# The first two attention iterations: values before queries, an earlier turn of the next probabilities, and weight pieces moved from the first iterations to the last

### Which function is being tuned?

```python
# x: (4, 256, 512); 32 heads, 8 key groups, D = 128, 4 heads to a group
h = layernorm(x)
q = h @ Wq.T                                   # 32 heads of 128
kc, vc = h @ Wk_down.T, h @ Wv_down.T          # latents, 32 to a group each
lat = concat([kc, vc], -1) per group, flattened
k_cmp, v_cmp = split(lat, 2)
k, v = k_cmp @ Wk_up.T, v_cmp @ Wv_up.T        # 8 groups of 128
attn = softmax(causal(q @ k.T / sqrt(D)))
x = x + layernorm((attn @ v) @ Wo.T)
h = layernorm(x)
# shared expert of 512 and 16 routed experts of 128, the best two of them for each token
x = x + layernorm(shared(h) + sum(top2 combine * expert(h)))
```

### Which lines change?

TensorE, iterations 0 and 1: `values(i + 2)` goes ahead of `queries(i + 2)`, and the next `turn_probs` ahead of `turn_queries(i + 2)`. In the other iterations TensorE's order is the same, only written differently. VectorE takes `v_low` before `o_low`, ScalarE `v_high` before `q_out`. In all iterations ScalarE copies the turned queries after one of the late weight pieces, where it was after all of them. `KEPT_BACK` moves pieces: by the sizes of the pieces the iterations took 4, 4, 4, 4, 4, 4, 3, 4 of them, and now take 3, 3, 4, 4, 4, 4, 4, 5.

```diff
+KEPT_BACK = [1] + [2] * (NG - 2) + [1]
...
+            turn_probs(0)
             for i in range(NG):
                 before, behind = PROJECTED[i]
-                turn_probs(i)
                 if i < 2:
                     late_keys(2 * i + 4)
...
                 attend(i)
+                if i < 2:
+
+                    values(i + 2)
+                    queries(i + 2)
+                    turn_probs(i + 1)
+                    turn_queries(i + 2)
+                    continue
                 if i + 2 < NG:
                     queries(i + 2)
-                if i < 2:
-                    values(i + 2)
                 for g in behind:
                     project(g, (2, 3) if g in before else range(HPG))
                 if i + 2 < NG:
                     turn_queries(i + 2)
+                if i + 1 < NG:
+                    turn_probs(i + 1)
...
-                todo = pieces_to(TO_CUT[i]) - n_cut[0] - (i >= NG - 2)
+                todo = pieces_to(TO_CUT[i]) - n_cut[0] - KEPT_BACK[i]
                 pT_low(i)
                 if i + 1 < NG:
                     row_max(i + 1)
-                cut(min(2, todo))
+                cut(2)
                 if i + 1 < NG:
                     normalise_probs(i + 1)
-                o_low(i)
                 if i < 2:
                     v_low(i + 2)
-                cut(todo - min(2, todo))
+                o_low(i)
+                cut(todo - 2)
...
-                todo = pieces_to(TO_CUT[i]) - n_cut[0] - (i >= NG - 2)
+                todo = pieces_to(TO_CUT[i]) - n_cut[0] - KEPT_BACK[i]
                 pT_high(i)
                 if i < 2:
                     late_k_out(2 * i + 4)
-                cut(min(2, todo))
+                cut(2)
                 if i + 1 < NG:
                     exponentials(i + 1)
                 o_high(i)
+                if i < 2:
+
+                    v_high(i + 2)
                 if i + 2 < NG:
                     q_out(i + 2)
-                if i < 2:
-                    v_high(i + 2)
-                cut(todo - min(2, todo))
+                cut(1)
                 if i + 2 < NG:
                     q_turn_out(i + 2)
+                cut(todo - 3)
```

### What does the profiler show before the change?

The page is one execution under the profiler, slowest core; times in us unless marked ns, Lnnn a source line. Parts: engine busy times, 40 slices in busy tenths (PEclk is TensorE's granted clock), DMA queues, the critical chain, the costliest instruction groups (busy, mean ns, idle before and its releaser), DMA issues.

```text
span 158.3 us, 2597 instructions; the slowest of 8 cores (157.5 to 158.3 us)
## 1 busy us (share of the span) xinstructions
PE 148.9 (94%) x882; PEld 129.0 (82%) x882; DVE 135.8 (86%) x319; ACT 114.9 (73%) x213; POOL 3.6 (2%) x12
## 2 busy tenths in 40 slices
PE   6879999999999999999999999999999999999970
PEld 6679999898888688888888888887877888888870
DVE  1866744899898999989899898998899999999864
ACT  3165865989798989888897986963765898777600
POOL 1300000000000000000000000011000000000001
PEclk9999999999999999999999999999999999999999
DMA  6999999999999999997786748473699499970001
GB/s 142 149 380 276 331 327 325 337 329 333 344 331 323 333 335 298 232 261 224 228 224 132 248 132 215 132 203 116 159 235 324 150 259 290 315 234 32 0 0 66
DMA packets 6636, 36.83 MB, mean 233 GB/s; under 512 B 864, under 2 KB 1248, under 8 KB 3040
## 3 DMA queue, kind: packets, MB, share of 16 engines
q1 hardware_dynamic: 6480, 36.54, 76.4%
q10 hardware_dynamic: 144, 0.13, 0.2%
HBM read 36.41 MB, written 0.26 MB: 232 GB/s over the span
## 4 chain that ended last, share of the span: by engine, by line
PE 78%; DMA 9%; DVE 6%; ACT 2%; SPq 1%; issue 1%; DVEq 0%; ACTq 0%
DMA raw<-w_q 9%; PE psS L322 6%; PE psS L326 6%; PE psS L323 6%; PE psQ L323 5%; PE psQ L326 5%; PE psQ L322 5%; PE psS L446 4%; PE psW L322 4%; PE psW L323 4%; PE psW L326 3%; DVE cut_lo L609 3%; PE psS L445 3%; PE psX L359 2%; PE psQ L359 2%; PE psX L384 2%
## 5 line engine op out<-in xcount | busy, mean ns | idle before, releaser
L609 DVE TENSOR_TENSOR cut_lo<-raw,cut_hi 128x1024 fp32r<-128x1024 f32 (+1 forms) x66 | 76.2, 1186 | 6.8 <-ACT cut_hi L856 6.6
L856 ACT ACTIVATE cut_hi<-raw 128x1024 fp32r<-128x1024 f32 (+1 forms) x66 | 64.8, 1031 | 1.6 <-DMA raw<-w_lat 1.5
L922 ACT ACTIVATE probs<-probs,nmax 128x128 f32<-128x128 f32 (+1 forms) x32 | 14.2, 445 | 3.4 <-DVE nmax L675 3.3
L322 PE MATMUL psS<-cut_hi,xT_hi 128*128 128x512 f32 x40 | 16.1, 402 | 0.1
L323 PE MATMUL psS<-cut_lo,xT_hi 128*128 128x512 f32 x40 | 15.8, 394 | 0.0
L326 PE MATMUL psS<-cut_hi,xT_lo 128*128 128x512 f32 x40 | 15.5, 396 | 0.0
L322 PE MATMUL psW<-cut_hi,o_hi 128*128 128x512 f32 x32 | 13.2, 411 | 0.4 <-issue 0.4
L323 PE MATMUL psW<-cut_lo,o_hi 128*128 128x512 f32 x32 | 12.6, 394 | 0.0
L338 PE MATMUL psX<-ident 128*128 128x128 f32 x66 | 9.6, 311 | 1.6 <-POOL ident L300 1.6
L856 ACT ACTIVATE hid_hi<-psT 128x256 fp32r<-128x256 f32 x10 | 3.8, 384 | 9.7 <-PE psT L569 9.7
L338 PEld LDWEIGHTS psX<-ident 128*128 128x128 f32 x66 | 9.3, 226 | 1.7 <-POOL ident L300 1.6
(11 more groups left out here) (184 smaller groups left out, 328.8 us busy)
## 6 DMA issues: line engine op xcount, KB each, us to landing
raw<-w_gu SPq DMA_DIRECT2D x10, 1024.0 KB, 6.7
raw<-w_q SPq DMA_DIRECT2D x8, 1024.0 KB, 16.7
raw<-w_o SPq DMA_DIRECT2D x8, 1024.0 KB, 12.1
raw<-w_dn SPq DMA_DIRECT2D x10, 512.0 KB, 4.7
raw<-w_lat SPq DMA_DIRECT2D x2, 512.0 KB, 8.8
raw<-w_k SPq DMA_DIRECT2D x1, 1024.0 KB, 11.5
raw<-w_v SPq DMA_DIRECT2D x1, 1024.0 KB, 19.2
x_own<-x SPq DMA_DIRECT2D x1, 256.0 KB, 3.3
```

Of the source, the lines that this page charges most:

```text
L322: nc.tensor.matmul(dst, hi_l, hi_r, start=start and n == 0, stop=False)
L609: nc.vector.tensor_tensor(cut_piece(cut_lo, c, q), raw_piece(c, q), fp(cut_piece(cut_hi, c, q)), ALU.subtract).then_inc(cut_done, 1)
L856: return nc.scalar.activation(dst, src, ACT.Copy)
L922: nc.scalar.activation(p, p, ACT.Exp, bias=nmax[:, i:i + 1], accum_out=rsum[:, i:i + 1]).then_inc(exp_done, 1)
```

### What were the times without the change?

| what | value |
|---|---|
| profiled execution, own time | 160.15 us |
| its span, slowest core (8 cores: 157.5 to 158.3) | 158.3 us |
| TensorE matmul / weight load busy | 148.9 us (94%) / 129.0 us (82%) |
| VectorE busy | 135.8 us (86%) |
| ScalarE busy | 114.9 us (73%) |
| granted TensorE clock, 8 cores | 0.993 to 1.000 |
| weight pieces through VectorE / ScalarE | 66, 76.2 us / 66, 64.8 us |
| first matmul of attend(0), (1), (2), (3) | at 35.26, 45.15, 55.02, 64.04 us |
| first matmul of attend(6), (7) | at 91.10, 98.58 us |
| `keep_warm` after the last projection | from 103.87 us |

### What did the forecast say?

TensorE was taken to bound the loop from iteration 2 on, with VectorE ending last at its end. -1.2 + 1.77 + 0.2 gave about +0.8 us at the statistics, taken as +0.7: 160.3 us, between 159.1 and 160.9.

### Did it help?

The edit cost 0.75% of the run time.

The kernel after the change takes 160.77 us (median of 6 runs, 160.52 to 161.62), the kernel before 159.63 us (6 runs, 159.32 to 159.77). The ratio is 1.0075 with a 95% interval of 1.0051 to 1.0099: slower by 1.1 us. Times and ratios are those of fast runs, but the trace of the experiment called copy back was taken in a slow one (164.52 us), whose lag lies mainly in one core, ahead of attend(0) and in its first step.

What follows compares the result with a forecast made beforehand.

Steps and rivals of the forecast that it cites:

- The gain at the front: First two iterations: removing two TensorE waits and their slower restarts gains 1.2 us, with 1.7 us as ceiling.
- two waits of TensorE: Iterations 0 and 1: scores wait 0.56 us for the turned queries' copy, the first projection 0.37 us for the values' low part.
- the second half: First projection's wait, 0.37 us: goes away because the values are finished before the queries.
- The price of the two pieces at the end: Iterations 6 and 7: one more 1.18 us piece each on VectorE costs 0.59 and 1.18 us, together 1.77 us.
- The copy in iterations 2 to 5: ScalarE's copy between two pieces may set VectorE back by 0.3 us more, never regained; 0.2 us in the sum.
- Behind the statistics: After VectorE's statistics of the projection: everything follows them one for one, since the same pieces are done as before.
- The sum: At the statistics: -1.2 + 1.77 + 0.2 = about +0.8 us, taken as +0.7 us at the end.
- The strongest way to the other side: Whole 1.7 us regained, VectorE's waits in iterations 2 to 6 absorb iteration 6's piece: -0.5 us, 159.1 us; faster 0.24.

Runs made afterwards that it cites:

- copy back: The changed kernel with ScalarE's copy of the turned queries behind all pieces again in iterations 2 to 5; ratio 1.0026 to the kernel before.

### Why was the prediction right, and where it was not?

Times here are read from the first matmul of the attend of group 0, called attend(0), to VectorE's first statistics of the projection (`BATCH_NORM_STATS2`), which took 69.05 us before and 70.31 us after; a piece is a weight piece of 1,024 columns. The main cause: at the end of the attention the statistics wait for VectorE, which in the kernel after the change shows no idle time from the end of iteration 5 on, and the change made that list end later, by two things. First, ScalarE now copies the turned queries between two weight pieces in iterations 2 to 5. VectorE gets the second piece later and runs behind TensorE for the rest of the loop. With that copy put back behind the pieces, and all else of the change kept, the way from attend(0) to the statistics fell from 70.31 to 69.47 us: 0.84 us of the measured 1.26. It costs so much only together with the moved pieces: with these put back as well, it cost 0.31 us (69.72 against 69.41 us). Second, two pieces of 1.14 us left the first two iterations for the last two. Done alone on the kernel before, that saved 1.03 us in front and cost 1.50 us behind, +0.5 us in all (69.56 against 69.05 us). The third part, the new order of values, queries and turned probabilities, hardly gains or loses beside moved pieces: with it the kernel that has its copy put back is at 69.47 us, without it at 69.56 us. The three add up: 0.84 + 0.51 - 0.09 = 1.26 us.

**The gain at the front.** The forecast was 1.2 us, from two waits of TensorE, 0.56 and 0.37 us, with their slower restarts; measured are 1.10 us. The size was right. The reason was right in half: fewer pieces ahead of the copy remove the first wait, as moving the pieces alone shows (that step falls from 9.89 to 9.08 us). But the prediction gave the second half to the values ahead of the queries. The new order as a whole does remove the wait at the first projection, which stays at 0.37 us with the pieces moved alone. Yet it brings another: between the queries and their turning now stand only the turned probabilities, and the turning waits for the copy to `q_sb`, twice 0.3 us in the waits of the weight loads of the kernel after:

```profile
PEld psX L385 <- ACT q_sb L864: 0.6, 2, 0.3
```

With the pieces and the later copies put back where they were, the rest of the change even loses: it took 69.41 us against 69.05, since VectorE is then late with the low part of the probabilities, and TensorE waits 0.43 and 0.46 us for it. Whether the order alone does this is not shown, because in that kernel the copy of the turned queries stands between two pieces in the first two iterations too, and VectorE waits 0.21 us behind it in each.

**The price of the two pieces at the end.** The forecast was 0.59 us for the piece more in iteration 6, which falls into a wait of VectorE, and 1.18 us for the one in iteration 7, together 1.77 us; the pieces moved alone cost 1.50 us, as the way from attend(7) to the statistics grew from 5.73 to 7.23 us. The mechanism held: the first fell partly into VectorE's 0.59 us of idle time and cost 0.46 us (`pT_lo`, the low part of the turned probabilities, starts 0.88 us before attend(6) and 0.36 us before attend(7) in the kernel before, 0.90 us before and 0.09 us after them with the pieces moved alone, so from the one `pT_lo` to the other it takes 7.48 + 0.88 - 0.36 = 8.00 us and 7.47 + 0.90 + 0.09 = 8.46 us). The second cost 7.23 - 0.09 - 5.73 - 0.36 = 1.05 us, somewhat less than the 1.14 us at which subtractions follow each other. With one piece taken from in front of the statistics they came 1.14 us sooner.

The Trainium skill, in VectorE: DVE Perf Modes, under The TRN2 errata, gives (N + 151) / 0.96 ns for a float32 `tensor_tensor` of N columns, from which 1.22 us is the estimate for a piece of 1,024 columns. This agrees with the rows of a single piece, 1.22 and 1.23 us; in the rows of two or three the next starts after 1.14 us (3 in 3.49 us), and that is what a piece more costs.

**The copy in iterations 2 to 5.** This was the step that failed by its size: "may set VectorE back by 0.3 us more", with 0.2 us in the sum and no working behind it, where 0.84 us were measured. VectorE waits hardly more in iteration 5 (0.51 us instead of 0.46). What counts is what it still had to do behind the wait: before, two pieces in one go after the idle time, now one piece, the idle time, then the other. So `pT_lo` starts 0.19 us before its attend instead of 0.88 us, and once VectorE has no idle time left, these 0.7 us arrive at the statistics whole: from that `pT_lo` to the statistics it is 15.6 us with and without the copy put back. The rest shows in the three steps of attend(3) to (6), which take 27.21 us instead of 27.09 with the copy put back.

**Behind the statistics.** The forecast that everything follows them one for one held: 54.0 us in both kernels. Nor could one of these pieces be put off behind them: with it moved there the way to the end grew from 53.9 to 55.1 us, as much as was saved before.

**The sum.** Forecast +0.8 us at the statistics, measured +1.26 us: the gain was taken 0.10 us too large, the pieces 0.27 us too dear and the copy 0.64 us too cheap, and 0.10 - 0.27 + 0.64 = 0.47 us is the difference but for rounding (the terms as they stand give +0.77 us). 160.3 us was forecast and 160.77 us measured, slower, as forecast, and within the range of 159.1 to 160.9, but by 0.13 us only: the term of the copy was out by a factor of four, and the range held because it was wide, not because it allowed for this. The strongest way to the other side, that VectorE's own waits take in the extra piece of iteration 6 and TensorE regains all of 1.7 us, failed on both: the first two steps from attend to attend stayed 0.3 us above the steady 9.02 us each, and VectorE's idle time from attend(0) to the statistics rose, from 3.3 us (1.9 before pieces, 0.8 before `v_lo`, 0.6 before `pT_lo`) to 4.7 us, all of it before pieces. Its work being the same, that is +1.4 us, about the whole loss.

What stays open: whether a move of the copy without moved pieces would cost as much. Beside unmoved pieces it cost 69.72 - 69.41 = 0.31 us, less than half, with the new order in place; on the kernel before alone it was not tried. The new order with unmoved pieces and the copy behind all of them in every iteration was not tried either.

### What carries over to other kernels?

An engine that is 85% busy can be the one that ends last: look for the last idle time in its rows before the point that matters, and from there on count every instruction in front of that point at its full price. When a piece of work is moved from a stage where the other engines have gaps to the end of a list without gaps, the gain in front is whatever wait it stood in (here 1.03 us for two pieces of 1.14 us), the price behind is the whole piece less what idle time there still takes in (here 0.46 us for the first, which met 0.59 us of idle time, and 1.05 us for the second). And an instruction put between a producer's two outputs can delay the second one's consumer even where the instruction itself was needed by nobody sooner: see first when its reader starts (here 0.65 us after the copy had ended in its old place).

The Trainium skill says in Perfetto Trace Analysis, Optimization Strategy, to find the gaps of the engine that one optimises for, within the regime of interest, and what they wait for. This case agrees: TensorE's gaps of 0.56 and 0.37 us in the first two iterations were closed, but the engine that ended last was VectorE, and its gaps counted, which grew from 3.3 to 4.7 us.

### What did the runs show of the hardware?

On one chip ran four variants of the changed kernel: with the moved pieces put back, with the copy put back, with both, and with one more piece put past the statistics. There the granted clock of TensorE fell below full speed ahead of the loop. From the windows (stretch, its length, busy time and count of each engine, granted clock, DMA share, GB/s) of the kernel before on its chip, and of the change with its pieces put back on the other:

```profile
18.00:34.00 16.00, 16.00 (x125) 15.28 (x125) 10.90 (x27) 12.16 (x28) 0.00 (x0) 1.00 1.00 329
```

```profile
18.00:34.00 16.00, 16.00 (x111) 15.24 (x111) 10.33 (x27) 11.46 (x26) 0.00 (x0) 0.86 1.00 344
```

TensorE was busy throughout in both, but the granted clock was 0.86 on average, below the upper of its two levels of 2.4 and 1.2 GHz, and 111 matmuls were done instead of 125. From attend(0) on the clock was at 0.99 or 1.00 again on 25 of the 32 cores of the four profiles; on the other seven it was 0.83 to 0.98 in the step to attend(1), which took 9.52 to 10.30 us there instead of 9.30 to 9.43, and from attend(1) to the statistics it was 1.00 on all cores. The steps up to attend(7) that the change and its variant with one piece put past the statistics share agree between the two chips to 0.03 us. So a comparison by marks holds across the two chips where the clock between the marks is full; the times of whole runs (161.98 us for the kernel before, 159.63 us elsewhere) do not compare.
